# Position scores of the second query half stored as 16 and 112 rows, with their loads placed between the stores in the DMA queue

### What is the reference?

```python
def rel_shift(x):
    b, h, q, k = x.shape
    x = jnp.pad(x, ((0, 0), (0, 0), (0, 0), (1, 0)))
    x = x.reshape(b, h, k + 1, q)[:, :, 1:, :].reshape(b, h, q, k)
    return x
scores1 = jnp.einsum('bhqd,bhkd->bhqk', q + r_w_bias[None, :, None, :], k)
rel = (pos_enc[0, :kL] @ Wk + bk).reshape(kL, H, hd).transpose(1, 0, 2)
scores2 = jnp.einsum('bhqd,hkd->bhqk', q + r_r_bias[None, :, None, :], rel)
scores2 = rel_shift(scores2)
scores = (scores1 + scores2) / scale
```

### What does the change do?

The second half's rows are stored in two DMAs for each group, as before, but cut at row 16 instead of at row 1: 16 rows ahead of the first half's loads, and 112 rows after them. The first half is still stored as 128 rows. The 112-row stores and the loads of the second half are issued in another order: before, four stores and then four loads; now, load `g` stands behind store `g + 1`. Each load still waits for both stores of its group, so the bytes written and read are the same.

```diff
+        EDGE = 16
...
             def store(u, g):
...
-                sp.dma_start(rows[HALF * u + u:HALF * u + HALF], padded[u:128, g, :, :].rearrange("p c j -> p (c j)")
+                first = EDGE if u else 0
+                sp.dma_start(rows[HALF * u + first:HALF * u + HALF], padded[first:128, g, :, :].rearrange("p c j -> p (c j)")
                              ).then_inc(S[f"x2_stored{u}{g}"], 16)
 
-            def first_row(g):
+            def first_rows(g):
...
-                sp.dma_start(rows[HALF:HALF + 1], padded[0:1, g, :, :].rearrange("p c j -> p (c j)")
+                sp.dma_start(rows[HALF:HALF + EDGE], padded[0:EDGE, g, :, :].rearrange("p c j -> p (c j)")
                              ).then_inc(S[f"x2_stored1{g}"], 16)
...
-            first_row(0)
-            first_row(1)
+            first_rows(0)
+            first_rows(1)
             load(0, 0)
-            first_row(2)
+            first_rows(2)
             load(0, 1)
-            first_row(3)
+            first_rows(3)
             load(0, 2)
             load(0, 3)
-            for g in range(G):
-                store(1, g)
-            for g in range(G):
-                load(1, g)
+            store(1, 0)
+            store(1, 1)
+            load(1, 0)
+            store(1, 2)
+            load(1, 1)
+            store(1, 3)
+            load(1, 2)
+            load(1, 3)
```

### What does the profiler show before the change?

One profiled execution on the slowest core, in us unless ns is written; L12 is line 12 of the kernel. 1 busy time (PEld: TensorE's weight loads), 2 busy tenths in 40 slices (PEclk: granted clock), 3 DMA queues, 4 the chain that ended last, 5 costly groups with the idle time before them and its releaser, 6 DMA issues.

```text
span 244.3 us, 3074 instructions; the slowest of 8 cores (238.4 to 244.3 us)
## 1 busy us (share of the span) xinstructions
PE 129.4 (53%) x1077; PEld 77.8 (32%) x1077; DVE 116.2 (48%) x319; ACT 78.4 (32%) x165; POOL 53.9 (22%) x95
## 2 busy tenths in 40 slices
PE   6589688659997400000000008673737774797581
PEld 3355454324566200000000005452513533463240
DVE  1597789841677340000000006973576654806673
ACT  0667466671244200000000002364014332361831
POOL 5204532764003520000000000393300001000511
PEclk9979858755589755555555556997558755557979
DMA  7840004855000000000007411000000000000000
GB/s 152 138 158 3 0 3 174 177 170 176 26 25 28 26 25 26 26 25 26 25 26 147 142 44 75 3 3 0 0 0 0 4 0 0 0 4 0 3 0 21
DMA packets 4105, 11.47 MB, mean 47 GB/s; under 512 B 377, under 2 KB 1402, under 8 KB 4090
## 3 DMA queue, kind: packets, MB, share of 16 engines
q1 hardware_dynamic: 4090, 11.27, 16.8%
HBM read 6.93 MB, written 4.34 MB: 46 GB/s over the span
## 4 chain that ended last, share of the span: by engine, by line
SPq 22%; PE 20%; DMA 16%; DVE 12%; issue 6%; ACT 6%; POOL 5%; POOLq 0%; DVEq 0%; ACTq 0%
SPq L287 22%; DMA rel<-scores_x 15%; PE ps L584 3%; PE ps L496 3%; DVE max_parts L1332 2%; PE ps L566 2%; POOL w L456 2%; ACT padded L1096 1%; PE ps L662 1%; PE ps L616 1%; PE ps L624 1%; PE ps L666 1%; PE ps L489 1%; ACT padded L1033 1%; PE ps L524 1%
## 5 line engine op out<-in xcount | busy, mean ns | idle before, releaser
L1323 DVE CUSTOM_DVE_ANT_0 rel_sum<-rel,ps 128x256 f32<-128x256 f32 x32 | 17.9, 618 | 61.4 <-DMA rel<-scores_x 57.6
L553 PE MATMUL ps<-columns,rel 128*128 128x128 f32 x64 | 11.1, 325 | 64.0 <-DMA rel<-scores_x 62.9
L553 PEld LDWEIGHTS ps<-columns,rel 128*128 128x128 f32 x64 | 9.5, 214 | 64.8 <-DMA rel<-scores_x 63.2
L1009 ACT ACTIVATE probs<-ps 128x512 f32<-128x512 f32 x48 | 26.0, 595 | 11.5 <-PE ps L566 11.4
L1062 ACT ACTIVATE rel<-ps 128x128 f32<-128x128 f32 x2 | 0.6, 277 | 69.0 <-PE ps L658 69.0
L1332 DVE TENSOR_REDUCE max_parts<-ps 128x4 f16<-128x1024 f32 x16 | 19.2, 1226 | 3.8 <-PE ps L524 3.7
L371 POOL TENSOR_TENSOR rstd<-var_eps,mhalf 128x1 f32<-128x1 f32 x10 | 5.6, 557 | 65.9 <-DVE var_eps L1347 65.9
L584 PE MATMUL ps<-probs,v_aug 128*32 128x128 f32 x384 | 19.6, 348 | 0.8 <-ACT probs L1009 0.6
L449 POOL TENSOR_TENSOR fp_value<-fp_value,fp_magic 128x352 f32<-128x352 f32 x1 | 0.9, 942 | 70.0 <-DVE fp_magic L1394 70.0
L524 PE MATMUL ps<-k_stack,q_stack 64*128 64x256 f16 x96 | 11.3, 329 | 9.4 <-DVE q_stack L1271 3.5
L584 PEld LDWEIGHTS ps<-probs,v_aug 128*32 128x32 f32 x384 | 12.3, 135 | 4.8 <-ACT probs L1009 2.0
(11 more groups left out here) (241 smaller groups left out, 263.0 us busy)
## 6 DMA issues: line engine op xcount, KB each, us to landing
rel<-scores_x SPq DMA_DIRECT2D x8, 512.0 KB, 5.4
scores_x<-padded SPq DMA_DIRECT2D x4, 514.0 KB, 6.8
scores_x<-padded SPq DMA_DIRECT2D x4, 510.0 KB
w_ffn<-dram_w_ffn SPq DMA_DIRECT2D x1, 560.0 KB, 11.8
in_x<-dram_in_x SPq DMA_DIRECT2D x1, 512.0 KB, 6.4
w<-dram_w SPq DMA_DIRECT2D x1, 512.0 KB, 8.4
in_a<-dram_in_a SPq DMA_DIRECT2D x1, 325.5 KB, 3.4
in_y<-dram_in_y SPq DMA_DIRECT2D x1, 256.0 KB, 9.3
```

Source lines behind the costliest of these rows:

```text
L553: pe.matmul(shifted_place(p, j, c), rel[:, u, g, HALF * c:HALF * c + HALF, j], ident, start=(j == 2 * p and c == 0), stop=False, is_transp ...
L1009: act.activation(probs[:, u, h:h + 2, :, :].rearrange("p h c t -> p (h c t)"), ps[:, SHIFT_BANK + p, :], ACT.Exp).then_inc(S["exp"], 1)
L1323: dve.tensor_tensor_reduce(rel_sum[:, j % 2, :], rel[:, u, g, :, j], ps[:, j // 2, (j % 2) * T:(j % 2) * T + T], 1.0, -3.0e38, ALU.add, AL ...
```

### What were the times without the change?

| | |
|---|---|
| Time, median of 3 runs | 246.54 us (245.97 to 247.72) |
| Profiled execution: its time | 246.13 us |
| Its span, slowest core | 244.3 us (cores 238.4 to 244.3) |
| Busy: TensorE, VectorE, ScalarE, GpSimd | 53%, 48%, 32%, 22% |
| Mean rate of DMA | 47 GB/s |

### What happened to the run time?

Run time went down by 23.7%.

The kernel takes 188.8 us (median of 4 runs, 187.0 to 189.26), against 246.99 us for the kernel before in the same comparison (4 runs, 245.97 to 247.72): a ratio of 0.763, 95% interval 0.758 to 0.769. The slowest core's span is 185.2 us, against 244.3 us.

A forecast was written before the change was run, and what follows sets the result against it. The prediction took the kernel around the change to be bound by the second half's stores alone. 246.5 - 59 = 187.5 us, with 1 us allowed for extra rows and clock, gave 188.3 us, range 185.5 to 192.5 us.

The forecast's parts named there:

- That the low rate came from the row count: Second half's stores: 127-row DMAs, not spread over the engines, move 25 to 28 GB/s; 112-row ones should reach about 170 GB/s.
- That the cut carries the gain, and the order little: Second half's stores and loads: 112-row stores run at the 128-row rate; the new order got no term.
- That the whole wait leaves: Second half's `rel`: there before TensorE wants it at 83.2 us and VectorE at 88.6 us, removing VectorE's 57.6 us wait.
- The sum: Whole kernel: TensorE's transpose of `rel` starts 59.2 us earlier and the feed-forward follows; 246.5 - 59 = 187.5 us.
- The allowance of 1 us: Early stores and TensorE's clock: 15 more rows in four stores (0.25 MB, 1.5 us of DMA) and a different climb, 1 us.

### Why was the prediction right?

The main cause of the measured outcome: a DMA of 127 rows was carried by one of the core's 16 DMA engines, at 25 to 28 GB/s and with the 16 engines busy 0.07 of the time. Four of them held the position scores' reload (`rel`) until 146 us, while VectorE on the slowest core had been ready since 88.6 us and stood still for 57.6 us. With the same bytes cut as 16 and 112 rows, stores and loads together move at 188 GB/s from 61 to 85 us, and the wait is gone: 246.99 us became 188.8 us.

- **That the low rate came from the row count.** The prediction read it from one plateau of 25 to 28 GB/s beside slices of 170 to 177 GB/s, and from 127 having no divisor but 1, where 112 and 16 are multiples of 16. The runs bear it out with other counts. With stores of 122 rows (2 x 61) the rate was 50 to 51 GB/s, the 16 engines were busy 0.13 of the time, and the kernel took 194.3 us. With 112 rows starting at partition 1, as the slow stores had, the rate was 186 GB/s and the time 188.9 us. So the start plays no part, nor does it matter whether the count is odd. The exact rule, which the prediction left open, is for every count in these runs the largest divisor of the row count up to 16. The pages' counts of packets under 512 B tell it from the greatest common divisor with 16, if each DMA leaves one such packet on each engine that it runs on: 377 before, 497 with 16 and 112 rows, 401 with 6 and 122, 497 with 1, 112 and 15, all four as the largest divisor gives them, where the common divisor would give 385 and 441 for the last two. The Trainium skill, "DMA: Bandwidth & Descriptors", in "Why a DMA increments its semaphore by 16 and not by 1", states this rule and names 127 partitions as a case of one engine. This case's rates agree, at 25 to 28 GB/s for one engine and 50 to 51 for two. In "Specifications" the same page of the Trainium skill gives about 27 GiB/s for one engine, which is 29 GB/s. That is somewhat above the 26 GB/s measured here from 66 to 126 us.
- **That the cut carries the gain, and the order little.** The forecast gave the order no term. With the cut alone and the old order of stores and loads the kernel took 188.5 us, as fast as with both. With the new order alone it took 235.6 us: 10.9 us better than before, since one group's work overlaps the next group's slow store (three waits of 15 to 17 us). VectorE's waits, 55.8 us before and 47.8 us then in the mean of the cores, account for about 8 of these 10.9 us; the rest is open. The 10.9 us aren't added to the cut's gain: with the cut the whole wait leaves, whatever the order.
- **That the whole wait leaves.** The second half's loads were forecast to land from 72 to between 85 and 88 us; they were issued from 69.0 to 81.1 us and landed within 7.4 us each, the last by about 85 us. In the trace after, no engine of any core waits for `rel`. Every core had this wait before, between 54.9 and 57.6 us on VectorE.
- **The sum.** 59 us was forecast off (59.2 unrounded, which with the 1 us of allowance gives the 188.3 us), and 58.2 us came off between the medians, 59.1 us between the slowest cores of the two profiled executions (244.3 and 185.2 us). The 59 was read on one core, core 7, whose wait was the longest. The same core set beside itself became shorter by 54.5 us (core 3) to 61.7 us (core 7 itself). On core 2, the slowest after, it was 57.3 us: a wait of 55.9 us, and 1.5 us less behind it, where TensorE no longer has to transpose `rel` ahead of the feed-forward. With so much scatter between cores, the half microsecond between 188.3 and 188.8 us is partly luck; the wait of some 55 to 58 us is not.
- **The allowance of 1 us, for 15 more rows in four early stores and for the clock.** The rows cost nothing that shows: VectorE came to the second half's `rel` at 88.1 to 91.2 us on the eight cores before, and at 87.1 to 89.8 us after. The granted clock did come out differently, but not one way. Behind the wait it was 0.69 to 0.75 before and 0.71 on all cores after. Core 0 went from 0.69 to 0.71 and took 1.6 us less there, core 3 from 0.75 to 0.71 and took 0.5 us more, though it too lost the transposes from this part. So the allowance was right in naming the clock, and no single size of it fits all cores.

### What carries over to other kernels?

When the DMA rate stands at a flat 25 GB/s, or at a small multiple of it, and the DMA engines' busy share at 1/16 or a small multiple of that (0.07 and 0.13 here), look at the row counts of what is under way before looking at queues, order or waits: in these runs a DMA got as many engines as the largest divisor of its rows that is at most 16. If a first row has to go early, send 16 rows early rather than one, or split the rest as 112 and 15; the two took 188.8 and 188.9 us here, and the extra early rows cost nothing measurable. Put SyncE's issues in a better order afterwards, if the rows then still wait.

### What did the runs show that was not expected?

- A DMA on one engine holds back the DMAs behind it in the same queue although they are spread over all engines. Before the change the first of the second half's four loads took 36.8 us from issue to landing, and most bytes of the loads had passed in the two slices at 142 to 147 GB/s, from about 128 to 140 us; the first group's `rel` was complete only at 146.1 us. From 140 to 146 us the core moved 31 GB/s again, near the rate of one engine, so a part of the load most likely stood behind the stores on the slow engine. With stores of 122 rows the longest load still took 12.4 us, against 7.4 us with 112.
- The order of issue is worth 10.9 us when the stores are slow and nothing that shows when they are fast. The same edit, measured on the other base, would have been judged quite differently.
- The spread between the cores' spans fell from 5.9 us (238.4 to 244.3) to 2.6 us (182.6 to 185.2). The traces show where it lies: before, the cores' waits ended between 143.4 and 146.8 us, and the stretch behind took 95.0 us at a granted clock of 0.75 on the shortest and 98.1 us at 0.71 on the longest; after, that stretch takes 95.4 to 95.8 us at 0.71 on every core. Why the clock came out alike after the change is open.
